# Re-laid orders of all engines and seven loads in flight, in a recommender tower with one-hot lookups

## The chip, the cores and the metric

One core of one Trainium2 chip. The metric is the device time of one execution in microseconds (us), the median of several runs.

## The reference, cut to what matters

A batch of 512 rows has 39 categorical ids each. Every id picks a row of 64 numbers from its field's table; only the sum of that row is used. All 741 products of two such sums, with 16 dense features, feed a three-layer tower in fp32.

```python
s = jnp.sum(x, axis=-1)              # x: (512, 39, 64), the looked-up rows
z = s[:, _ROW] * s[:, _COL]          # 741 pairs i < j
h = jnp.concatenate([z, dense_ctx], axis=1)
h = jnp.maximum(h @ W_top1 + b_top1, 0.0)   # 757 -> 512
h = jnp.maximum(h @ W_top2 + b_top2, 0.0)   # 512 -> 256
y = h @ W_top3                              # 256 -> 1
```

## The kernel before, in words

29 fields have small tables (8 or 10 blocks of 128 rows). They stand in eight groups of 4, 4, 4, 3, 4, 4, 4 and 2 fields. Their tables are loaded whole, in two halves per group (`load_tables(g, half)`), and DVE sums every table row (`sum_rows`, L569); for half of group 7 ACT does it (L306). The sums are split into three bf16 parts (`split_rows(k)`, for groups 2k and 2k + 1, L553 to L562, which releases `row_parts_ready`).

The lookup is done with matmuls. A **unit** is one or two matmuls whose result ACT turns into one-hot rows of two fields ("fields", L390, evicted at L284) or into block masks of two groups ("blocks", L400, evicted at L288). Units alternate between two pairs of the four banks of `h1_ps`; each unit from the third on waits until the unit two places before it is evicted, and runs one filling matmul on zeros first (`keep_warm`, L372). A blocks unit needs `block_query`, which DVE makes from the block digits (L635, L636), and the weights `block_w_sb`. `lookups(g)` (L414) multiplies the row parts with the one-hots, `keep_block(g)` (DVE, L587) masks the result, `collect(g)` (L426) gathers it into `turn_ps`, and ACT copies that to `sums_t` (`copy_small_sums`, L293).

The ten large tables are not loaded: POOL gathers their rows with 40 indirect DMAs (L252), DVE sums them in four portions (`sum_large`, L594), and `place(k)` (L435) adds them.

The 741 pairs stand in six chunks, worked off in seven steps. `select(n)` (L446) brings the left and right factor of each pair into `pair_ps`, ACT copies the left one (`copy_left`, L314), DVE multiplies (`multiply_pairs`, L606), and `layer1(n)` (L460) adds the chunk's product with `w1_sb` into `h1_ps`. `layer1(0)` uses the same banks as the units, so it waits until all 19 are evicted. Then `layer2` and `layer3` follow (L473, L484). `add_zeros(n)` (L377) are filling matmuls on zeros.

Each engine runs an order written out by hand; PE, ACT, DVE and POOL run in order, each waiting at an instruction until its semaphore is there. Loads are issued by SP (L200) in a written order; a load waits until the fourth before it has landed.

Of the kernel before, what the change touches and what calls it, by code (L numbers as in the profile page):

```python
# [48 lines left out]
def chunks_of_pairs():  # L49
# [5 lines left out]
    for n, f in enumerate(LARGE):  # L55
# [10 lines left out]
STAGES = 6  # L66


UNITS = [("fields", 0, 0), ("fields", 0, 2), ("blocks", 0), ("fields", 1, 0), ("fields", 1, 2), ("fields", 2, 0),
         ("fields", 2, 2), ("blocks", 1), ("fields", 3, 0), ("fields", 3, 2), ("fields", 4, 0), ("fields", 4, 2),  # L70
         ("blocks", 2), ("fields", 5, 0), ("fields", 5, 2), ("fields", 6, 0), ("fields", 6, 2), ("blocks", 3),
         ("fields", 7, 0)]
ONEHOTS_BY = [max(u for u, unit in enumerate(UNITS) if unit[:2] == ("fields", g)) + 1 for g in range(GROUPS)]
MASKS_BY = [UNITS.index(("blocks", g // 2)) + 1 for g in range(GROUPS)]

# [1 line left out]
F_ROW_BIAS, F_BLOCK_BIAS, F_STEP, F_BSTEP, F_DELTA, F_B2, F_W3, F_INT, F_SLOT = 0, 1, 2, 3, 4, 12, 14, 16, 18  # L77
F_ALL = F_SLOT + 4

B_ROWS = 64  # L80
# [4 lines left out]
def build(nc, gather_ids, row_ids, block_ids, tables, large, consts, coef, block_w, bconsts, selectors, w1, w2, dense_t,  # L85
          out):
    fp32, bf16, i32 = mybir.dt.float32, mybir.dt.bfloat16, mybir.dt.int32
    ALU, ACT, AX = mybir.AluOpType, mybir.ActivationFunctionType, mybir.AxisListType

    with ExitStack() as ctx:  # L90
# [102 lines left out]
        @block.sync  # L193
        def _(sp):
            issued = []

            def load(dst, src, loaded):
                if len(issued) >= 4:
                    sp.wait_ge(issued[-4], 16)
                sp.dma_start(dst, src).then_inc(loaded, 16)  # L200
                issued.append(loaded)

            def load_tables(g, half):
                cut = GROUP_FIRST[g] + GROUP_SIZE[g] // 2
                a, b = FIRST_BLOCK[(GROUP_FIRST[g], cut)[half]], FIRST_BLOCK[(cut, GROUP_FIRST[g + 1])[half]]
                load(tables_sb[:, a:b, :], tables[:, a:b, :], tables_loaded[g][half])

            def load_w1(c):
                load(w1_sb[:, c, :], w1[:, c, :], w1_loaded[c])

            def load_selectors(k, c0, c1):
                load(sel_sb[:, 2 * c0:2 * c1, :], selectors[:, 2 * c0:2 * c1, :], sel_loaded[k])

            sp.dma_start(gid_sb[:, :], gather_ids).then_inc(gid_loaded, 16)
            sp.dma_start(rid_sb[:, :], row_ids).then_inc(rid_loaded, 16)
            load_tables(0, 0)
            load_tables(0, 1)
            load(block_w_sb[0:B_ROWS, :], block_w, block_w_loaded)
            load_tables(1, 0)
            load_tables(1, 1)  # L220
            load_tables(2, 0)
            load(bconsts_sb[:, :], bconsts, bconsts_loaded)
            load_tables(2, 1)
            load_tables(3, 0)
            load_tables(3, 1)
            load_selectors(0, 0, 1)
            load_tables(4, 0)
            load_tables(4, 1)
            load_w1(0)
            load_tables(7, 0)  # L230
            load_tables(7, 1)
            for g in (5, 6):
                load_tables(g, 0)
                load_tables(g, 1)
            load_selectors(1, 1, 3)
            load_w1(1)
            load_w1(2)
            load_selectors(2, 3, CHUNKS)
            for c in range(3, CHUNKS):
                load_w1(c)  # L240
            load(w2_sb[:, :, :], w2, w2_loaded)
            for h in range(2):
                sp.wait_ge(y_ready, h + 1)
                sp.dma_start(out.rearrange("b a -> a b")[:, h * HALF:(h + 1) * HALF], y[:, h * HALF:(h + 1) * HALF])\
                  .then_inc(out_stored, 16)
            sp.wait_ge(out_stored, 32)
# [19 lines left out]
        def _(act):  # L266
# [11 lines left out]
            def evict_unit(u):  # L278
                bank = 2 * (u % 2)
                act.wait_ge(units_made, u + 1)  # L280
                if UNITS[u][0] == "fields":
                    _, g, j = UNITS[u]
                    f, n = GROUP_FIRST[g] + j, min(2, GROUP_SIZE[g] - j)
                    nc.scalar.activation(onehot[:, f:f + n, :], h1_ps[:, bank:bank + n, :], ACT.Relu,  # L284
                                         bias=consts_sb[:, F_ROW_BIAS:F_ROW_BIAS + 1]).then_inc(units_evicted, 1)
                else:
                    g = 2 * UNITS[u][1]
                    nc.scalar.activation(mask[:, g:g + 2, :], h1_ps[:, bank:bank + 2, :], ACT.Relu,  # L288
                                         bias=consts_sb[:, F_BLOCK_BIAS:F_BLOCK_BIAS + 1]).then_inc(units_evicted, 1)
# [48 lines left out]
                evict_unit(u)  # L338
            copy_small_sums(0, 4)
            evict_unit(15)  # L340
            evict_unit(16)
            copy_left(0)
            evict_unit(17)
            evict_unit(18)
            sum_rows(BY_SCALAR)
            copy_small_sums(1, 6)
            copy_left(1)
# [20 lines left out]
        def _(pe):  # L368
# [123 lines left out]
            lookups(0)  # L492
            lookups(1)
            unit(8)
            collect(0)
            collect(1)
            for u in range(9, 13):
                unit(u)
            lookups(2)
            lookups(3)  # L500
            unit(13)
# [5 lines left out]
            select(0)  # L507
            for u in range(16, 19):
                unit(u)
            pe.wait_ge(units_evicted, len(UNITS))  # L510
            lookups(4)
            lookups(5)
            pe.wait_ge(dense_loaded, 16)
            pe.wait_ge(sel_loaded[1], 16)
            layer1(0, lambda i: i == 0 and (collect(4), collect(5)) or i == 2 and select(1))
            layer1(1, lambda i: i == 0 and (lookups(6), lookups(7)) or i == 2 and (collect(6), collect(7)))
            select(2)
            add_zeros(6)
            pe.wait_ge(sel_loaded[2], 16)
            layer1(2, lambda i: i == 0 and (place(0), place(1)) or i == 2 and select(3))  # L520
            add_zeros(4)
            layer1(3, lambda i: i == 0 and select(4))
            layer1(4)
            pe.wait_ge(w2_loaded, 16)
# [15 lines left out]
        def _(dve):  # L540
# [87 lines left out]
            for j in range(4):  # L628
                nc.vector.tensor_scalar(slot_query[:, j, :], row_query[:, :], consts_sb[:, F_SLOT + j:F_SLOT + j + 1],
                                        None, ALU.mult).then_inc(slots_ready, 1)  # L630
            sum_rows(0, 0)
            sum_rows(0, 1)
            sum_rows(1, 0)
            dve.wait_ge(bid_loaded, 16)
            link(nc.vector.tensor_scalar(block_digit[:, :], bid_sb[:, :], 7, None, ALU.logical_shift_right))  # L635
            nc.vector.scalar_tensor_tensor(block_query[0:B_ROWS, :], block_digit[:, :],  # L636
                                           consts_sb[0:B_ROWS, F_BSTEP:F_BSTEP + 1],
                                           block_digit[:, :], ALU.add, ALU.mult).then_inc(block_query_ready, 1)
            sum_rows(1, 1)
            split_rows(0, (lambda: sum_rows(2, 0), lambda: None))  # L640
            keep_block(0)
            keep_block(1)
            sum_rows(2, 1)
            sum_rows(3, 0)
            sum_rows(3, 1)
            split_rows(1, (lambda: sum_rows(4, 0), lambda: None))
            keep_block(2)
            keep_block(3)
            sum_rows(4, 1)
            sum_rows(5, 0)  # L650
            multiply_pairs(0)
            sum_rows(5, 1)
            split_rows(2, (lambda: sum_rows(6, 0), lambda: None))
            keep_block(4)
            keep_block(5)
            sum_rows(6, 1)
            multiply_pairs(1)
            sum_rows(7, 1)
# [109 lines left out]
```

## Time and profile before

| | us |
|---|---|
| median of 3 runs | 87.6 (86.9 to 88.15) |
| the profiled execution's own time | 88.22 |
| its span in the trace | 86.4 |
| busy: PE, DVE, ACT, POOL | 68.1, 44.5, 36.3, 38.3 |
| mean granted clock of PE | 0.921 of full |

The span is what the engines' records cover; the execution's own time is 1.8 us more. PE shows the largest share of busy time (79%), but that holds filling matmuls and two stretches at the lower clock. 13.1 MB are moved, 152 GB/s over the span, nearly all in its first half.

### The profile page before, as it was taken

Reading aid. Unit: us, or ns where it says so; the run is one execution under the profiler, and the core shown is the slowest. Engines: PE = TensorE matmul, PEld = TensorE weight load, DVE = VectorE, ACT = ScalarE, POOL = GpSimd, SP = SyncE. Lnnn points to the kernel's source line nnn. Section 1 sums busy time; section 2 is a strip of 40 time slices with the busy share of each in tenths; the row PEclk is TensorE's granted clock in tenths of the full one; section 3 lists DMA queues with packets and bytes.
Section 4 is the critical chain, followed back from the end, with each engine's and each line's share of the span. In section 5 each row is a group of like instructions: output and inputs, shape, how many; then the busy total and the mean of one; then the engine's idle time right before and its main releaser. Section 6 shows DMA issues by size and latency. Waiting matters only on the chain.

```text
span 86.4 us, 834 instructions
## 1 busy us (share of the span) xinstructions
PE 68.1 (79%) x255; PEld 30.9 (36%) x255; DVE 44.5 (52%) x85; ACT 36.3 (42%) x71; POOL 38.3 (44%) x44
## 2 busy tenths in 40 slices
PE   4996108989973947307999589999999999999991
PEld 1342002212211312003342143343547885738840
DVE  5596597703997961896800979430262302512120
ACT  0696403799894598991022002222020313213201
POOL 0587778778777877777787774000000000000000
PEclk9999975579999999995558999999999999999999
DMA  1999999699988999777841111000000000000000
GB/s 14 274 322 301 379 339 353 183 300 332 360 279 224 393 395 371 230 235 223 284 150 29 20 30 30 4 0 0 0 0 0 0 0 0 8 0 0 0 0 0
DMA packets 5930, 13.10 MB, mean 152 GB/s; under 512 B 1555, under 2 KB 2069, under 8 KB 5926
## 3 DMA queue, kind: packets, MB, share of 16 engines
q1 hardware_dynamic: 4260, 11.52, 39.1%
q0 software_dynamic: 1280, 1.31, 6.7%
q10 hardware_dynamic: 386, 0.21, 0.9%
q8 instruction: 2, 0.03, 0.1%
q14 instruction: 2, 0.02, 0.0%
HBM read 13.04 MB, written 0.00 MB: 151 GB/s over the span
## 4 chain that ended last, share of the span: by engine, by line
PE 56%; DVE 14%; ACT 9%; DMA 9%; issue 7%; SPq 3%; DVEq 0%
PE h_ps L460 26%; DMA tables_sb<-tables 9%; DVE row_sums L569 7%; ACT onehot L284 5%; PE look_ps L473 4%; PE h_ps L390 4%; PE pair_ps L446 3%; PE h_ps L372 3%; PE h_ps L377 2%; ACT left L314 2%; PE look_ps L414 2%; PE turn_ps L426 2%; PE pair_ps L473 2%; PE turn_ps L473 2%; DVE masked L587 2%
## 5 line engine op out<-in xcount | busy, mean ns | idle before, releaser
L252 POOL DMA_INDIRECT gathered<-large,gid_sb x40 | 38.1, 953 | 14.2 <-issue 11.9
L460 PE MATMUL h_ps<-z,w_sb 128*128 128x512 f32 (+3 forms) x64 | 26.0, 537 | 0.9 <-DVE z L606 0.6
L569 DVE TENSOR_REDUCE row_sums<-tables_sb 128x16 f32<-128x1024 f32 (+3 forms) x15 | 18.7, 1256 | 3.0 <-DMA tables_sb<-tables 3.0
L284 ACT ACTIVATE onehot<-h_ps,consts_sb 128x1024 bf16<-128x1024 f32 (+1 forms) x15 | 16.0, 1085 | 4.4 <-PE h_ps L390 4.4
L460 PEld LDWEIGHTS h_ps<-z,w_sb 128*128 128x128 f32 (+2 forms) x64 | 12.1, 203 | 9.3 <-issue 5.6
L606 DVE TENSOR_TENSOR z<-pair_ps,left 128x512 f32<-128x512 f32 (+2 forms) x7 | 4.3, 615 | 20.0 <-ACT left L314 20.0
L390 PE MATMUL h_ps<-slot_query,row_w 128*128 128x512 bf16 x29 | 9.9, 431 | 0.0
L372 PE MATMUL h_ps<-zeros 128*128 128x512 bf16 x17 | 7.4, 434 | 2.0 <-ACT onehot L284 2.0
L314 ACT ACTIVATE left<-pair_ps 128x512 f32<-128x512 f32 (+1 forms) x7 | 3.7, 535 | 10.8 <-PE pair_ps L446 10.8
L414 PE MATMUL look_ps<-onehot,row_parts 128*32 128x512 bf16 x16 | 1.8, 443 | 6.4 <-issue 4.2
L372 PE MATMUL turn_ps<-zeros 128*128 128x512 bf16 x18 | 5.8, 499 | 1.2 <-DVE zeros L616 1.2
L288 ACT ACTIVATE mask<-h_ps,consts_sb 128x1024 bf16<-128x1024 f32 x4 | 4.5, 1115 | 4.7 <-PE h_ps L400 4.7
L400 PE MATMUL h_ps<-block_query,block_w_sb 128*128 128x512 bf16 x8 | 2.8, 436 | 4.2 <-DVE block_query L636 4.2
L293 ACT ACTIVATE sums_t<-turn_ps 128x512 bf16<-128x512 f32 x3 | 1.8, 594 | 9.8 <-PE turn_ps L426 9.8
L587 DVE TENSOR_TENSOR masked<-look_ps,mask 128x512 bf16<-128x512 f32 x4 | 2.8, 692 | 5.8 <-PE look_ps L414 5.8
L372 PEld LDWEIGHTS h_ps<-zeros 128*128 128x128 bf16 x17 | 1.7, 100 | 8.8 <-ACT onehot L284 7.2
L446 PE MATMUL pair_ps<-sums_t,sel_sb 128*128 128x512 bf16 (+1 forms) x16 | 3.8, 326 | 1.1 <-ACT sums_t L293 1.1
L377 PE MATMUL h_ps<-zeros 128*128 128x512 bf16 x18 | 4.5, 379 | 0.0
L320 ACT ACTIVATE h<-h_ps 128x256 f32<-128x256 f32 x4 | 1.5, 384 | 6.3 <-PE h_ps L460 6.3
L390 PEld LDWEIGHTS h_ps<-slot_query,row_w 128*128 128x128 bf16 x29 | 3.0, 105 | 2.9 <-issue 1.2
L614 DVE TENSOR_SCALAR h<-h_ps 128x256 f32<-128x256 f32 x4 | 1.7, 425 | 4.5 <-PE h_ps L460 4.5
L298 ACT ACTIVATE sums_t<-turn_ps 128x256 bf16<-128x256 f32 (+1 forms) x3 | 1.4, 455 | 5.8 <-PE turn_ps L435 5.8
(53 smaller groups left out, 60.7 us busy)
## 6 DMA issues: line engine op xcount, KB each, us to landing
tables_sb<-tables SPq DMA_DIRECT2D x6, 640.0 KB, 7.0
tables_sb<-tables SPq DMA_DIRECT2D x7, 512.0 KB, 6.3
w_sb<-w SPq DMA_DIRECT2D x6, 256.0 KB, 4.4
gathered<-large,gid_sb POOLq DMA_INDIRECT x40, 4.7
tables_sb<-tables SPq DMA_DIRECT2D x2, 320.0 KB, 5.8
w_sb<-w SPq DMA_DIRECT2D x1, 512.0 KB, 4.0
rid_sb<-row_ids SPq DMA_DIRECT2D x1, 256.0 KB, 2.9
tables_sb<-tables SPq DMA_DIRECT2D x1, 256.0 KB, 4.7
```

What stands on the lines that cost most here:

```text
L252: pool.indirect_dma_start(out=gathered[:, t, n, :], out_offset=None, in_=large[n], in_offset=bass.IndirectOffsetOnAxis(ap=gid_sb[:, k:k + ...
L284: nc.scalar.activation(onehot[:, f:f + n, :], h1_ps[:, bank:bank + n, :], ACT.Relu, bias=consts_sb[:, F_ROW_BIAS:F_ROW_BIAS + 1]).then_inc ...
L288: nc.scalar.activation(mask[:, g:g + 2, :], h1_ps[:, bank:bank + 2, :], ACT.Relu, bias=consts_sb[:, F_BLOCK_BIAS:F_BLOCK_BIAS + 1]).then_i ...
L314: nc.scalar.activation(left[:, n % 2, 0:len(chunks) * w], pair_ps[:, 0, 0:len(chunks) * w], ACT.Copy)\
L372: nc.tensor.matmul(bank, zeros[:, 0:P], zeros[:, :], start=True, stop=True)
L377: nc.tensor.matmul(h1_ps[:, k % 4, :], zeros[:, 0:P], zeros[:, :], start=False, stop=False, skip_group_check=True)
L390: last = nc.tensor.matmul(h1_ps[:, bank + n, :], row_w[:, g, :], slot_query[:, j + n, :], start=True, stop=True)
L446: last = nc.tensor.matmul(pair_ps[:, side, i * w:(i + 1) * w], sel_sb[:, 2 * c + side, :], sums_t[:, stage, at:at + w], start=True, stop=True)
L460: last = nc.tensor.matmul(h1_ps[:, m, at:at + w], w1_sb[0:rows, c, m * P:(m + 1) * P], z[0:rows, c, at:at + w], start=(c == 0), stop=(c == ...
L473: last = nc.tensor.matmul(h2_ps(h, m), w2_sb[:, k, m * P:(m + 1) * P], h1[:, k, cols], start=(k == 0), stop=(k == HIDDEN1 // P - 1), skip_ ...
L569: step(nc.vector.tensor_reduce(row_sums[:, f0:f1, 0:blocks], tables_sb[:, a:b, :].rearrange("p (f c) d -> p f c d", c=blocks), op=ALU.add, ...
L587: nc.vector.tensor_tensor(masked[0:rows, g % 4, :], look(g)[0:rows, :], mask[0:rows, g, :], ALU.mult)\
```

## The change

Nothing is computed differently; the orders are.

- Units: the four blocks units move from places 2, 7, 12 and 17 (counted from 0) to 4, 9, 14 and 18; the fields units keep their order.
- Loads: up to seven in flight instead of four; `block_w` is second; the tables of groups 2 to 4 follow each other; `w1` chunk 0 and half 1 of group 7 move behind group 5's tables.
- DVE: block digits and query come after the first table sum instead of the third; a table sum stands before `keep_block(0)`; `split_rows(1)` and `split_rows(2)` have no table sum between their steps any more.
- ACT: `copy_left(0)` comes before the eviction of unit 16 instead of after it.
- PE: unit 9 comes before the first collects; the wait for all evictions comes after `lookups(4)` and `(5)`; two filling matmuls are put before `layer1(1)`, two are taken away before `layer1(2)` and four before `layer1(3)`.

```diff
@@ -66,10 +66,10 @@
 STAGES = 6
 
 
-UNITS = [("fields", 0, 0), ("fields", 0, 2), ("blocks", 0), ("fields", 1, 0), ("fields", 1, 2), ("fields", 2, 0),
-         ("fields", 2, 2), ("blocks", 1), ("fields", 3, 0), ("fields", 3, 2), ("fields", 4, 0), ("fields", 4, 2),
-         ("blocks", 2), ("fields", 5, 0), ("fields", 5, 2), ("fields", 6, 0), ("fields", 6, 2), ("blocks", 3),
-         ("fields", 7, 0)]
+UNITS = [("fields", 0, 0), ("fields", 0, 2), ("fields", 1, 0), ("fields", 1, 2), ("blocks", 0), ("fields", 2, 0),
+         ("fields", 2, 2), ("fields", 3, 0), ("fields", 3, 2), ("blocks", 1), ("fields", 4, 0), ("fields", 4, 2),
+         ("fields", 5, 0), ("fields", 5, 2), ("blocks", 2), ("fields", 6, 0), ("fields", 6, 2), ("fields", 7, 0),
+         ("blocks", 3)]
 ONEHOTS_BY = [max(u for u, unit in enumerate(UNITS) if unit[:2] == ("fields", g)) + 1 for g in range(GROUPS)]
 MASKS_BY = [UNITS.index(("blocks", g // 2)) + 1 for g in range(GROUPS)]
 
@@ -195,8 +195,8 @@
             issued = []
 
             def load(dst, src, loaded):
-                if len(issued) >= 4:
-                    sp.wait_ge(issued[-4], 16)
+                if len(issued) >= 7:
+                    sp.wait_ge(issued[-7], 16)
                 sp.dma_start(dst, src).then_inc(loaded, 16)
                 issued.append(loaded)
 
@@ -214,25 +214,23 @@
             sp.dma_start(gid_sb[:, :], gather_ids).then_inc(gid_loaded, 16)
             sp.dma_start(rid_sb[:, :], row_ids).then_inc(rid_loaded, 16)
             load_tables(0, 0)
+            load(block_w_sb[0:B_ROWS, :], block_w, block_w_loaded)
             load_tables(0, 1)
-            load(block_w_sb[0:B_ROWS, :], block_w, block_w_loaded)
             load_tables(1, 0)
             load_tables(1, 1)
-            load_tables(2, 0)
             load(bconsts_sb[:, :], bconsts, bconsts_loaded)
-            load_tables(2, 1)
-            load_tables(3, 0)
-            load_tables(3, 1)
-            load_selectors(0, 0, 1)
-            load_tables(4, 0)
-            load_tables(4, 1)
-            load_w1(0)
-            load_tables(7, 0)
-            load_tables(7, 1)
-            for g in (5, 6):
+            for g in (2, 3, 4):
                 load_tables(g, 0)
                 load_tables(g, 1)
+            load_selectors(0, 0, 1)
+            load_tables(7, 0)
+            load_tables(5, 0)
+            load_tables(5, 1)
+            load_w1(0)
             load_selectors(1, 1, 3)
+            load_tables(6, 0)
+            load_tables(6, 1)
+            load_tables(7, 1)
             load_w1(1)
             load_w1(2)
             load_selectors(2, 3, CHUNKS)
@@ -338,10 +336,9 @@
                 evict_unit(u)
             copy_small_sums(0, 4)
             evict_unit(15)
-            evict_unit(16)
             copy_left(0)
-            evict_unit(17)
-            evict_unit(18)
+            for u in range(16, 19):
+                evict_unit(u)
             sum_rows(BY_SCALAR)
             copy_small_sums(1, 6)
             copy_left(1)
@@ -492,10 +489,12 @@
             lookups(0)
             lookups(1)
             unit(8)
+            unit(9)
             collect(0)
             collect(1)
-            for u in range(9, 13):
-                unit(u)
+            unit(10)
+            unit(11)
+            unit(12)
             lookups(2)
             lookups(3)
             unit(13)
@@ -507,18 +506,18 @@
             select(0)
             for u in range(16, 19):
                 unit(u)
-            pe.wait_ge(units_evicted, len(UNITS))
             lookups(4)
             lookups(5)
+            pe.wait_ge(units_evicted, len(UNITS))
             pe.wait_ge(dense_loaded, 16)
             pe.wait_ge(sel_loaded[1], 16)
             layer1(0, lambda i: i == 0 and (collect(4), collect(5)) or i == 2 and select(1))
+            add_zeros(2)
             layer1(1, lambda i: i == 0 and (lookups(6), lookups(7)) or i == 2 and (collect(6), collect(7)))
             select(2)
-            add_zeros(6)
+            add_zeros(4)
             pe.wait_ge(sel_loaded[2], 16)
             layer1(2, lambda i: i == 0 and (place(0), place(1)) or i == 2 and select(3))
-            add_zeros(4)
             layer1(3, lambda i: i == 0 and select(4))
             layer1(4)
             pe.wait_ge(w2_loaded, 16)
@@ -629,30 +628,32 @@
                 nc.vector.tensor_scalar(slot_query[:, j, :], row_query[:, :], consts_sb[:, F_SLOT + j:F_SLOT + j + 1],
                                         None, ALU.mult).then_inc(slots_ready, 1)
             sum_rows(0, 0)
-            sum_rows(0, 1)
-            sum_rows(1, 0)
             dve.wait_ge(bid_loaded, 16)
             link(nc.vector.tensor_scalar(block_digit[:, :], bid_sb[:, :], 7, None, ALU.logical_shift_right))
             nc.vector.scalar_tensor_tensor(block_query[0:B_ROWS, :], block_digit[:, :],
-                                           consts_sb[0:B_ROWS, F_BSTEP:F_BSTEP + 1],
-                                           block_digit[:, :], ALU.add, ALU.mult).then_inc(block_query_ready, 1)
+                                           consts_sb[0:B_ROWS, F_BSTEP:F_BSTEP + 1], block_digit[:, :], ALU.add,
+                                           ALU.mult).then_inc(block_query_ready, 1)
+            sum_rows(0, 1)
+            sum_rows(1, 0)
             sum_rows(1, 1)
             split_rows(0, (lambda: sum_rows(2, 0), lambda: None))
+            sum_rows(2, 1)
             keep_block(0)
             keep_block(1)
-            sum_rows(2, 1)
             sum_rows(3, 0)
             sum_rows(3, 1)
-            split_rows(1, (lambda: sum_rows(4, 0), lambda: None))
+            split_rows(1)
+            sum_rows(4, 0)
             keep_block(2)
             keep_block(3)
             sum_rows(4, 1)
             sum_rows(5, 0)
             multiply_pairs(0)
             sum_rows(5, 1)
-            split_rows(2, (lambda: sum_rows(6, 0), lambda: None))
+            split_rows(2)
             keep_block(4)
             keep_block(5)
+            sum_rows(6, 0)
             sum_rows(6, 1)
             multiply_pairs(1)
             sum_rows(7, 1)
```

## Rows read from the trace of the kernel before

**Rows 1.** The page: busy tenths of PE and its granted clock in 40 slices of 2.16 us

```profile
PE   4996108989973947307999589999999999999991
PEclk9999975579999999995558999999999999999999
```

**Rows 2.** The waits: engine line waited for: us in total, times, longest

```profile
PE h_ps L400 <- DVE block_query L636: 4.2, 1, 4.2
PE look_ps L414 <- issue: 4.2, 1, 4.2
```

**Rows 3.** The timeline, DVE, 6 to 16 us: start, us, instruction [idle before]

```profile
6.67 1.21 DVE L569 TENSOR_REDUCE row_sums<-tables_sb 128x16 f32<-128x1024 f32 x1
...
8.71 1.22 DVE L569 TENSOR_REDUCE row_sums<-tables_sb 128x16 f32<-128x1024 f32 x1 [0.84 <-DMA tables_sb<-tables]
...
10.89 1.22 DVE L569 TENSOR_REDUCE row_sums<-tables_sb 128x16 f32<-128x1024 f32 x1 [0.96 <-DMA tables_sb<-tables]
...
12.47 0.74 DVE L636 SCALAR_TENSOR_TENSOR block_query<-block_digit,consts_sb 64x512 bf16<-64x512 int32 x1
...
15.03 1.22 DVE L569 TENSOR_REDUCE row_sums<-tables_sb 128x16 f32<-128x1024 f32 x1 [0.45 <-DMA tables_sb<-tables]
```

**Rows 4.** The timeline, DVE and PE, 35 to 40 us, before the second stall's end

```profile
35.47 1.47 DVE L569 TENSOR_REDUCE row_sums<-tables_sb 128x20 f32<-128x1280 f32 x1
...
37.09 1.48 DVE L569 TENSOR_REDUCE row_sums<-tables_sb 128x20 f32<-128x1280 f32 x1
...
39.11 0.24 DVE L562 TENSOR_TENSOR row_parts<-row_rest,row_parts 128x80 bf16<-128x80 f32 x1
...
39.46 0.62 PE L414 MATMUL look_ps<-onehot,row_parts 128*32 128x512 bf16 x4 [4.24 <-issue]
```

**Rows 5.** The timeline, first to second step of layer 1, 40 to 49 us

```profile
40.43 2.08 PE L460 MATMUL h_ps<-z,w_sb 122*128 122x512 f32 x2
...
46.83 0.60 ACT L314 ACTIVATE left<-pair_ps 128x512 f32<-128x512 f32 x1 [2.83 <-PE pair_ps L446]
...
47.45 0.69 DVE L606 TENSOR_TENSOR z<-pair_ps,left 128x512 f32<-128x512 f32 x1 [4.60 <-ACT left L314]
...
48.20 1.12 PE L460 MATMUL h_ps<-z,w_sb 128*128 128x512 f32 x2 [0.55 <-DVE z L606]
```

**Rows 6.** The timeline: evictions of units on ACT, and a short pause of PE

```profile
7.51 1.11 ACT L284 ACTIVATE onehot<-h_ps,consts_sb 128x1024 bf16<-128x1024 f32 x1 [0.72 <-PE h_ps L390]
...
18.31 2.12 ACT L284 ACTIVATE onehot<-h_ps,consts_sb 128x1024 bf16<-128x1024 f32 x2 [0.17 <-PE h_ps L390]
...
27.26 0.40 PE L414 MATMUL look_ps<-onehot,row_parts 128*32 128x512 bf16 x4 [1.61 <-DVE row_parts L562]
```

**Rows 7.** Busy time by stretch: window, length, engines, granted clock, DMA share, GB/s

```profile
0.00:14.00 14.00, 7.79 (x25) 2.89 (x26) 10.19 (x18) 6.05 (x12) 8.97 (x13) 0.92 0.88 278
...
20.00:24.00 4.00, 3.79 (x22) 1.14 (x21) 3.25 (x5) 3.59 (x5) 3.09 (x4) 1.00 0.95 347
24.00:28.00 4.00, 2.08 (x14) 0.56 (x13) 3.32 (x7) 2.81 (x3) 2.88 (x4) 1.00 0.81 241
28.00:34.00 6.00, 4.50 (x19) 1.50 (x17) 3.95 (x4) 4.50 (x5) 4.68 (x5) 1.00 1.01 398
```

**Rows 8.** The timeline: a masking, a split's first and last step

```profile
20.75 0.69 DVE L587 TENSOR_TENSOR masked<-look_ps,mask 128x512 bf16<-128x512 f32 x1 [3.84 <-PE look_ps L414]
...
48.91 0.19 DVE L553 CAST row_parts<-row_sums 128x60 bf16<-128x60 f32 x1
...
49.64 0.22 DVE L562 TENSOR_TENSOR row_parts<-row_rest,row_parts 128x60 bf16<-128x60 f32 x1
```

**Rows 9.** The tile tables_sb: ACT's sums, ns min/median/max, first and last start

```profile
L306 ACT ACTIVATE tables_sb<-tables_sb x10: 252/260/272, 36.7 to 38.9; 128x64 f32<-128x64 f32 x10
```

**Rows 10.** The timeline: the last of 40 gathers on POOL, the last large sum on DVE

```profile
51.89 0.95 POOL L252 DMA_INDIRECT gathered<-large,gid_sb  x1 [0.31 <-issue]
...
73.35 0.54 DVE L594 TENSOR_REDUCE large_sums<-gathered 128x6 f32<-128x384 f32 x1
```

## The prediction

> **What bounds the kernel now.** I began with the slices of the page [rows 1]: PE is the busiest engine, but it has two holes, in slices 5 and 6 and in slices 17 and 18, and behind each of them the granted clock falls from full speed (2.4 GHz) to half (1.2 GHz) for about three slices. So I asked the waits how long these holes are: 4.2 us each [rows 2]. The first ends with DVE's block query, the second, whose releaser the view doesn't name, with a lookup. The timeline says why. Hole 1: PE's third unit is the blocks unit, and its query is made on DVE only after three table sums, two of which wait for their loads; it is ready at 13.2 us [rows 3]. Hole 2: `lookups(4)` needs `split_rows(2)`, which ends at 39.35, because two table sums of 1.5 us stand before and inside it [rows 4], and the first of them stands behind `multiply_pairs(0)`. From `layer1(1)` at 48.20 us on [rows 5] the clock is full and PE has hardly a hole, up to the end of the span at 86.4. So the kernel is a head of 48.2 us in which waits decide, and a tail of 38.2 us in which PE does. The loads matter only in the head.
>
> **The tail: no change.** Its order on PE differs in filling matmuls alone: six become two before `layer1(1)` plus four before `layer1(2)`, and the four before `layer1(3)` go. The step behind each still waits for its product on DVE (`z_ready`), so I cost them at nothing: what they covered becomes waiting. If a fill delays a ready step, it costs 0.2 us apiece; the four that go could give back that much. Of the tail's other inputs the gathers are the slowest: POOL starts the last at 51.9 us [rows 10], it is summed at 73.35 before and would be summed about 62 after, so even 5 us from start to landing leaves room. The tail stays 38.2 us, and all depends on when `layer1(1)` starts.
>
> **The head, step by step.** I lay the new orders out with measured durations: a table sum back to back costs 1.13 us (8 + 8 blocks), 1.4 (10 + 10) or 0.6 (8); a masking 0.6; a split from first to last step 0.95 to 1.05 [rows 8]; an eviction on ACT 1.0 to 1.05, since it is ACT and not PE that paces the units at full clock [rows 6].
>
> 1. *Block query.* DVE's first sum starts at 6.67 [rows 3] and ends at 7.85; the two digit steps cost 1.1 us together, so the query is there at 9.1, not 13.2. The first blocks unit is now the fifth, which ACT's pace asks for at about 10.7. Hole 1 is gone, units 0 to 7 are evicted by 15.8, and the clock should not fall.
> 2. *First split.* The sums of groups 0 and 1 still wait for their loads, which land in the order of issue: 10.89 for the first half of group 1 [rows 3], 12.4 for the second. The half 0 of group 2 has the same bytes ahead of it, but no longer waits for a slot: 14.3 instead of 15.03 [rows 3]. So the sum runs 14.3 to 15.5 and the parts are ready at 16.2. PE has waited since 14.6, 1.6 us. A pause of 1.6 us in the old trace [rows 6] brought no fall of the clock.
> 3. *Second split.* DVE runs on without a wait: one sum to 17.4, two maskings to 18.6, sums of group 3 to 20.4, the split to 21.5. Before, PE's unit 8 and ACT had waited for this until 27.2. PE reaches `lookups(2)` at 21.6, after unit 12, so PE and DVE are level here.
> 4. *First product.* DVE: sum to 22.9, maskings to 24.1, sums to 25.6 and 27.0. PE: collects to 24.5, unit 14 evicted from 25.1 to 26.2, copy of the sums to 26.7, `select(0)` to 27.3; ACT copies the left factor to 28.2, after unit 15; the product is ready at 28.9. DVE waits 1.2 us here, the only place where the chain goes over PE and ACT.
> 5. *Third split.* One sum to 30.3, split to 31.35. The sum that stood inside it is gone (1.4 us). Units 16 to 18 are evicted by 31.3, so both arrive together. Lookups, then `layer1(0)` at 31.9 instead of 40.43 [rows 5]: 8.5 us earlier.
> 6. *Layer 1, step 0.* Before, 40.43 to ACT's copy at 46.83 is 6.4 us, all at half clock [rows 1, 5]. At full clock it is 3.2, plus 0.6 in which collects wait for maskings: 3.8. From that copy to `layer1(1)` it is 1.37 as before [rows 5]. ACT's ten sums, 0.25 us each [rows 9], run 31.3 to 33.8 beside it and don't delay `select(1)` at 35.0. `layer1(1)` starts at 31.9 + 3.8 + 1.4 = 37.05, against 48.20.
>
> That is 11.15 us less: 8.5 from the earlier start, 2.6 from the clock.
>
> **Are the loads there in time?** This cost isn't seen in the old trace, so I bound it. By 14 us 3.89 MB were moved (14 us at 278 GB/s [rows 7]). Up to the second half of group 5, which the third split needs at 28.9, there are 8.32 MB with the gathers of that time. From the load before each landing to DVE's start there is about 1.1 us between byte count and semaphore. With four in flight the stretches at a slot shortage ran at 241 GB/s and the well fed ones at 347 and 398 [rows 7]. With seven I take 347: the 4.43 MB take 12.8 us, landing 27.9, one microsecond early; group 4's halves at 20.8 and 23 are 0.6 and 1 us early, group 5's first half 0.6 late, in DVE's pause of step 4. At 398 nothing waits. At 270 the landing is 31.5, 2.6 late. So the loads are close behind the chain everywhere, and the depth does decide something: 0 to 2.6 us, I take 0.3 for small slips.
>
> The Trainium skill, "DMA: Bandwidth & Descriptors", section Specifications, gives about 358 GB/s as the HBM limit of a core. The stretch at 398 [rows 7] is above it, so here the trace doesn't agree; by the page's figure the landing would be an estimated 27.5, and the sum would not change.
>
> **Sum.** Span 86.4 - 11.15 + 0.3 = 75.55; with the 1.82 us around it 77.4, against 88.22 of the profiled execution. That one lies 0.6 above the median of 87.6, so on the median's scale: **76.8 us**.
>
> **Rivals.**
>
> *A. The depth gives nothing.* If landing times go by bytes as before, group 5's second half lands near 31 (33.06 before, less 0.58 MB that moved behind it), 2.2 us late. 78.9 us. For it: the share of the DMA engines was already 0.81 in the slowest stretch [rows 7]. Against it: the rate there was 241, not 350.
>
> *B. The seven share.* If loads in flight divide the engines among them, the first halves land together near 10 us; the query comes at 11.3, the first split at 18, and all behind it is 2 us late: 78.8. Against it: with four in flight the landings came one after another, 1.5 us apart for 0.5 MB [rows 3]. The Trainium skill ("DMA: Bandwidth & Descriptors", section Queues, rings and completion order) says that each engine takes descriptors in ring order but that completion isn't first in, first out; the trace shows order held at the times of rows 3.
>
> *C. The clock falls anyway.* Pauses of 1.6, 1.0 and 1.4 us remain (steps 2, 4, 5), in a stretch where PE is only partly busy. If it falls before `layer1(0)`, step 6 costs what it did: 2.6 to 3 us more, 79.6. Against it: from 24 to 28 us PE was busy for half the time at full clock [rows 7].
>
> *D. Slower.* The deep queue lowers the total rate, the gathers' packets and seven loads hindering each other. The table halves then set the whole head. Group 5's second half reaches `layer1(0)` 3.0 us later by steps 4 and 5; a result 2% slower needs it at 39.2 if the clock falls too, which is 4.43 MB in 24 us, 184 GB/s. It decides below that; at 170 GB/s: 91. The worst fed stretch above had 241.
>
> *E. No change.* The order of DVE hides another wait that I've missed and gives back 9 us; I know none.
>
> **Chances.** Forecast 0.62 (76.8, own range 75.5 to 78); A and B together 0.16 (78.9); C 0.13 (79.6); D 0.02; E 0.03; the rest, 0.04, a still shorter head. The range, 75.3 to 79.9, takes in A to C and the spread of runs of 0.6 us either side; the top allows little for A and C together. Faster by over 2% is everything but D and E and a bit of doubt: 0.94; within 2%, which is about what a measurement of this kernel tells from no change, 0.04; slower 0.02.
>
> **What the profile after would show.** Right: no half clock anywhere before the end of the kernel; `block_query` at 9.1; split ends at 16.2, 21.5 and 31.4; `layer1(0)` at 31.9 and `layer1(1)` at 37.05; tail 38.2; DMA near 350 GB/s from 14 to 35 us, with its end about 37. Wrong: a table sum that waits for its load after 16 us (A); the first sum starting after 9 us (B); half clock between 27 and 37 us (C); a `place` that waits for a gather would show the tail's assumption wrong.

## The result, and the profile after

The changed kernel takes 77.19 us (median of 4 runs, 76.94 to 79.71) against 87.27 us for the kernel before, measured beside it: ratio 0.882, 95% interval 0.873 to 0.892. The profiled execution took 76.94 us, its span 75.1 us. One of the four executions had a mean granted clock of 0.978 instead of 1.0 and took 79.71 us; the ratio leaves it out, and the clock comes back below because an experiment turns on it.

The page after, busy tenths of PE, DMA share and GB/s in 40 slices, now of 1.88 us. There is no line of the granted clock, as it never fell:

```profile
PE   3999577859796494599959969979999999999990
DMA  0799999999999999999611120111100000000000
GB/s 5 206 349 253 397 373 381 374 384 388 367 402 382 369 387 387 359 370 373 222 22 34 23 35 17 35 17 35 17 0 0 0 0 9 0 0 0 1 0 1
```

PE's low digits in the middle of [rows 1] are gone: between the first slice and the last its lowest digit is 4. The DMA share has no dip from slice 3 to slice 19. The waits (engine, line, waited for: us in total, times, longest) answer to [rows 2]:

```profile
PE look_ps L411 <- DVE row_parts L561: 2.9, 3, 1.3
DVE row_sums L568 <- DMA tables_sb<-tables: 0.8, 2, 0.6
```

No wait for the block query is left, and the longest wait for a lookup's parts is 1.3 us instead of 4.2. The timeline of DVE, with the steps of the prediction in order (answers to [rows 3] and [rows 4]):

```profile
8.27 0.74 DVE L633 SCALAR_TENSOR_TENSOR block_query<-block_digit,consts_sb 64x512 bf16<-64x512 int32 x1
...
13.80 1.22 DVE L568 TENSOR_REDUCE row_sums<-tables_sb 128x16 f32<-128x1024 f32 x1
...
15.44 0.24 DVE L561 TENSOR_TENSOR row_parts<-row_rest,row_parts 128x80 bf16<-128x80 f32 x1
...
20.55 0.30 DVE L561 TENSOR_TENSOR row_parts<-row_rest,row_parts 128x70 bf16<-128x70 f32 x1
...
27.70 0.69 DVE L605 TENSOR_TENSOR z<-pair_ps,left 105x512 f32<-105x512 f32 x1 [1.28 <-ACT left L312]
...
30.57 0.28 DVE L561 TENSOR_TENSOR row_parts<-row_rest,row_parts 128x80 bf16<-128x80 f32 x1
```

And PE, from the third split to the second step of layer 1 (answers to [rows 5]):

```profile
30.90 0.40 PE L411 MATMUL look_ps<-onehot,row_parts 128*32 128x512 bf16 x4 [1.31 <-DVE row_parts L561]
...
31.44 1.13 PE L457 MATMUL h_ps<-z,w_sb 122*128 122x512 f32 x2
...
36.71 1.12 PE L457 MATMUL h_ps<-z,w_sb 128*128 128x512 f32 x2
```

Layer 1 starts at 31.44 instead of 40.43 (9.0 us), its second step 5.27 us later instead of 7.77 (2.5 us), and the tail takes 38.4 us instead of 38.2. The stretches (length, busy time of PE, PEld, DVE, ACT, POOL, granted clock, DMA share, GB/s) answer to [rows 7]:

```profile
20.00:24.00 4.00, 3.01 (x17) 0.96 (x18) 3.91 (x7) 3.40 (x4) 3.09 (x4) 1.00 1.04 386
24.00:28.00 4.00, 2.87 (x14) 1.04 (x12) 2.62 (x3) 3.42 (x5) 2.85 (x4) 1.00 1.05 381
28.00:34.00 6.00, 3.95 (x18) 1.56 (x19) 5.30 (x9) 5.71 (x24) 4.71 (x5) 1.00 1.03 371
```

From 14 to 24 us the head is now made of DVE, which is busy for 3.91 of the last 4 of these. From 24 to 28 us it is busy for 2.62 of 4: there it waits 1.28 us for the left factor, which comes over PE and ACT.

### The profile page after: what moved, and what is told of

The parts are those of the page before. It is cut to its first block, busy times and chain, and to the rows that moved or that the text cites. A ratio compares the mean times of both kernels' runs of the same rounds, so it can differ in the third digit from the quotient of the medians.

```text
span 75.1 us, 822 instructions
## 1 busy us (share of the span) xinstructions
PE 62.5 (83%) x248; PEld 29.3 (39%) x251; DVE 44.9 (60%) x85; ACT 35.8 (48%) x71; POOL 38.2 (51%) x44
## 4 chain that ended last, share of the span: by engine, by line
PE 47%; DVE 19%; DMA 12%; ACT 10%; SPq 5%; issue 5%; DVEq 0%
PE h_ps L457 24%; DMA tables_sb<-tables 12%; PE look_ps L470 5%; DVE row_sums L568 5%; DVE masked L586 5%; ACT left L312 4%; DVE z L605 4%; SPq L200 4%; PE pair_ps L443 3%; ACT onehot L282 3%; PE pair_ps L470 2%; PE turn_ps L470 2%; PE turn_ps L423 2%; PE look_ps L481 2%; PE look_ps L411 2%
## 5 line engine op out<-in xcount | busy, mean ns | idle before, releaser
L250 POOL DMA_INDIRECT gathered<-large,gid_sb x40 | 38.0, 951 | 14.3 <-issue 11.9
L457 PE MATMUL h_ps<-z,w_sb 128*128 128x512 f32 (+3 forms) x64 | 23.8, 500 | 1.4 <-issue 0.6
L282 ACT ACTIVATE onehot<-h_ps,consts_sb 128x1024 bf16<-128x1024 f32 (+1 forms) x15 | 15.5, 1082 | 2.5 <-PE h_ps L387 1.7
L457 PEld LDWEIGHTS h_ps<-z,w_sb 128*128 128x128 f32 (+2 forms) x64 | 11.3, 190 | 8.9 <-issue 4.8
L369 PE MATMUL h_ps<-zeros 128*128 128x512 bf16 x17 | 6.5, 385 | 2.9 <-ACT onehot L282 2.6
L387 PE MATMUL h_ps<-slot_query,row_w 128*128 128x512 bf16 x28 | 8.2, 379 | 0.0
L369 PEld LDWEIGHTS turn_ps<-zeros 128*128 128x128 bf16 x18 | 2.2, 129 | 4.7 <-issue 2.9
L470 PE MATMUL look_ps<-h,w_sb 128*128 128x256 f32 x16 | 3.8, 382 | 0.0
L374 PE MATMUL h_ps<-zeros 128*128 128x512 bf16 x13 | 3.5, 379 | 0.1
```

The costliest lines, as they stand in the source:

```text
L250: pool.indirect_dma_start(out=gathered[:, t, n, :], out_offset=None, in_=large[n], in_offset=bass.IndirectOffsetOnAxis(ap=gid_sb[:, k:k + ...
L369: nc.tensor.matmul(bank, zeros[:, 0:P], zeros[:, :], start=True, stop=True)
L387: last = nc.tensor.matmul(h1_ps[:, bank + n, :], row_w[:, g, :], slot_query[:, j + n, :], start=True, stop=True)
L457: last = nc.tensor.matmul(h1_ps[:, m, at:at + w], w1_sb[0:rows, c, m * P:(m + 1) * P], z[0:rows, c, at:at + w], start=(c == 0), stop=(c == ...
L470: last = nc.tensor.matmul(h2_ps(h, m), w2_sb[:, k, m * P:(m + 1) * P], h1[:, k, cols], start=(k == 0), stop=(k == HIDDEN1 // P - 1), skip_ ...
```

## The experiments

Each was timed beside the kernel before, whose medians were 86.9 to 87.5 us. For single executions I give time and mean granted clock.

### What the depth of loads does: two runs

Four loads in flight in the changed kernel:

```diff
-                if len(issued) >= 7:
-                    sp.wait_ge(issued[-7], 16)
+                if len(issued) >= 4:
+                    sp.wait_ge(issued[-4], 16)
```

> The changed kernel with four loads in flight instead of seven; its load order stays. My account: the second half of group 5 lands 1.5 to 2.6 us after DVE wants it (28.3 us in the changed kernel), so the span goes from 75.1 to between 76.6 and 77.7, and DVE's table sums show waits for loads between 16 and 30 us. Rival, the depth gives nothing and the orders do all: at most 0.4 us, no such waits.

78.26 us, ratio 0.895 (0.885 to 0.906), span 76.2. The medians and the profiled spans are 1.1 us above those of the changed kernel; but two of the four executions had a clock of 0.978, and the two at 1.0, 77.64 and 77.98, are 0.4 to 1.0 above those of the changed kernel at 1.0. So the depth is worth 0.4 to 1.1 us. The rival is out by the waits for loads, which it said would not be there, and barely by the time; my price was too high. The waits, two stretches, and PE at the first lookups and at layer 1:

```profile
DVE row_sums L568 <- DMA tables_sb<-tables: 2.8, 5, 0.9
```

```profile
24.00:28.00 4.00, 2.54 (x11) 0.95 (x12) 3.20 (x4) 3.08 (x4) 3.03 (x4) 1.00 0.98 331
28.00:34.00 6.00, 3.98 (x21) 1.34 (x21) 4.72 (x10) 6.00 (x23) 4.53 (x5) 1.00 0.95 332
```

```profile
17.03 0.40 PE L411 MATMUL look_ps<-onehot,row_parts 128*32 128x512 bf16 x4 [1.51 <-DVE row_parts L561]
...
32.63 1.12 PE L457 MATMUL h_ps<-z,w_sb 122*128 122x512 f32 x2
```

DVE waits 2.0 us more for loads. The rate is 331 GB/s where the old order of loads had 241 [rows 7] and seven in flight have 371 to 381. But the time isn't lost where I expected it. Four of the five waits stand before the first split is done: the first lookups start 1.3 us later (17.03 instead of 15.74), and layer 1 is 1.2 us later. The fifth, 0.80 us for the first half of group 5, is absorbed by the pause before the first product, which shrinks from 1.28 to 0.58 us. For the second half of group 5, on which my price rested, DVE did not wait. Nor do the 1.3 us stand clear of what executions with seven in flight differ by: in their traces of the changed kernel and its variants with the same start, the first lookups begin between 15.3 and 17.7 us.

The old kernel with seven in flight (the same two lines, the other way round):

> The old kernel with seven loads in flight, nothing else. My account: both holes of PE stay, since the block query still waits for the sums of the first three halves and the first product for ACT; no load was the last to arrive where the old chain was decided, so the span stays at 86.4 within 0.3 us. Rival, the loads are what bounded it: 2 us or more less, and a shorter second hole.

87.11 us, ratio 0.997 (0.992 to 1.002): no change that can be told (0.7 us less at most), although the loads ran well:

```profile
PE look_ps L414 <- issue: 4.1, 1, 4.1
PE h_ps L400 <- issue: 2.2, 1, 2.2
```

```profile
24.00:28.00 4.00, 2.19 (x14) 0.73 (x14) 3.35 (x7) 2.14 (x3) 2.98 (x4) 1.00 1.04 394
```

394 GB/s instead of 241, and hole 2 is still 4.1 us. Hole 1 is 2.2 us in this trace instead of 4.2, which I had not expected. The profiled execution was the fastest of the ten, with a span of 84.7, outside my 0.3 us, while the median stayed. So the depth is worth 0.7 us at most before the orders are mended, and 0.4 to 1.1 us after. The order of the loads was never changed alone; what it is worth isn't shown.

### What hole 1 is worth: two runs

The block digits and the list of units of the change, alone in the old kernel (in the other run the reverse, in the changed kernel):

```diff
-UNITS = [("fields", 0, 0), ("fields", 0, 2), ("blocks", 0), ("fields", 1, 0), ("fields", 1, 2), ("fields", 2, 0),
+UNITS = [("fields", 0, 0), ("fields", 0, 2), ("fields", 1, 0), ("fields", 1, 2), ("blocks", 0), ("fields", 2, 0),
...
             sum_rows(0, 0)
-            sum_rows(0, 1)
-            sum_rows(1, 0)
             dve.wait_ge(bid_loaded, 16)
...
+            sum_rows(0, 1)
+            sum_rows(1, 0)
```

> The old kernel with two edits of the change: the block digits and query after DVE's first sum, and the new list of units. My account: hole 1 and its half clock go, but the first splits then wait for loads that four in flight bring late (group 4 at 23.5 us), so only 1.5 us of the 4 us hole come through, hole 2 and its half clock stay: span 84.9, 84 to 85.5. Rival, the parts add up: 4 us less, 82.4.

84.34 us, ratio 0.965 (0.957 to 0.974), 3.1 us less by the medians. My account missed: four of the five executions have spans from 81.8 to 82.8, outside my 84 to 85.5 and around the rival's 82.4. Only the profiled one, at 84.8, lies where I put it; it is the longest of the five. DVE in it:

```profile
24.05 1.49 DVE L569 TENSOR_REDUCE row_sums<-tables_sb 128x20 f32<-128x1280 f32 x1 [1.75 <-DMA tables_sb<-tables]
```

The wait for group 4's load is where I put it in this trace, but the times don't divide cleanly between it and the clock, whose mean went from 0.938 to 0.979 in the five. How much each gives stays open.

> The changed kernel with the old list of units, and block digits and query after the third sum again. My account: the query is ready near 13 us, PE stands still for 4 us, its clock falls, the units run at 1.3 us each, and the first lookups move from 15.7 to about 20 us; nothing else can take that back now, so the span grows by 3 to 5 us, to 78 to 80. Rival, the hole is worth what it is worth in the old kernel (see the run with these two edits alone): 1.5 us.

80.57 us, ratio 0.924 (0.915 to 0.933), span 78.4: 3.3 us more, as expected, with a hole of 3.7 us. So hole 1 with its clock is worth about 3 us in either kernel, and this run's rival (1.5) is out. The hole:

```profile
13.20 1.01 PE L397 MATMUL h_ps<-block_query,block_w_sb 128*128 128x512 bf16 x2 [3.68 <-issue]
```

### The clock of layer 1 alone

```diff
             for u in range(16, 19):
                 unit(u)
+            pe.wait_ge(masked_ready, 3)
+            keep_warm(19, look_ps[:, :])
             pe.wait_ge(units_evicted, len(UNITS))
```

> The old kernel with 19 filling matmuls on zeros in its second hole, just before the lookups of group 4, so that PE is busy for 4.1 of the 4.2 us. It prices the clock alone. My account: no half clock from 39 to 46 us, the first step of layer 1 starts as before at 40.4, the second starts 2.6 us earlier, span 83.8. Rival, the waits between ACT, DVE and PE hide the clock: less than 1 us.

85.29 us, ratio 0.975 (0.963 to 0.986), 2.2 us less by the medians, spans from 82.6 to 84.4 around the 83.8 expected. Its first and second step of layer 1:

```profile
40.93 1.12 PE L460 MATMUL h_ps<-z,w_sb 122*128 122x512 f32 x2
...
46.19 1.12 PE L460 MATMUL h_ps<-z,w_sb 128*128 128x512 f32 x2 [0.55 <-DVE z L608]
```

5.26 us between them instead of 7.77, the same as in the changed kernel. PE works on zeros here in place of the pause, and nothing else is changed, so the 2.6 us that I gave to the clock are shown to be the clock's (2.5).

### Three orders undone in the changed kernel

```diff
-            split_rows(1)
-            sum_rows(4, 0)
+            split_rows(1, (lambda: sum_rows(4, 0), lambda: None))
...
-            split_rows(2)
+            split_rows(2, (lambda: sum_rows(6, 0), lambda: None))
```

> The changed kernel with a table sum between the steps of the second and third split again, as before. My account: the second split is ready 1.4 us later, of which 0.6 come through to the first product, the third another 1.4 us later, and layer 1 starts 2 us later: span 77.1, 76.6 to 77.4. Rival, DVE is busy anyway and only the order changes: within 0.3 us.

One execution at clock 1.0 took 78.45 us, 1.3 to 1.5 above those of the changed kernel at 1.0; three at 0.978 took 80.3 to 80.7. Layer 1 began at 33.30 instead of 31.44 in the profiled one, before its clock fell: 1.9 us later, near the 2 expected. The rival is out.

```diff
-            copy_left(0)
-            for u in range(16, 19):
-                evict_unit(u)
+            evict_unit(16)
+            copy_left(0)
+            evict_unit(17)
+            evict_unit(18)
```

> The changed kernel with ACT's copy of the left factor behind the eviction of unit 16 again. My account: DVE already waits 1.3 us for that copy and will wait 1.0 us more, so the third split and layer 1 come 1.0 us later: span 76.1. Rival, the evictions end at the same time and layer 1 waits for them too: within 0.3 us.

81.34 us, ratio 0.935 (0.924 to 0.946): 4.2 us more, four times my price, in all four executions (clock 0.956 to 0.957). The PE clock line of its page, and PE around the third lookup:

```profile
PEclk9999999999999999555799999999999999999999
```

```profile
32.56 0.62 PE L412 MATMUL look_ps<-onehot,row_parts 128*32 128x512 bf16 x4 [2.81 <-issue]
...
33.53 2.08 PE L458 MATMUL h_ps<-z,w_sb 122*128 122x512 f32 x2
...
41.17 1.12 PE L458 MATMUL h_ps<-z,w_sb 128*128 128x512 f32 x2
```

The lookup is 1.7 us late, not 1.0, since the eviction of unit 16 itself waits 0.4 us for PE and then stands ahead of the copy. That makes the pause 2.8 us instead of 1.3, the clock falls to half in it (at 31.7 us), and the first step of layer 1 takes 7.64 us again instead of 5.27.

```diff
-            add_zeros(2)
...
-            add_zeros(4)
+            add_zeros(6)
...
+            add_zeros(4)
```

> The changed kernel with the filling matmuls of layer 1 as before: none before the second step, six before the third, four before the fourth. My account: all of them cover waits for products, so the span stays at 75.1 within 0.2 us. Rival, they delay ready work: up to 1 us more.

77.13 us in the one execution at clock 1.0, inside the 76.94 to 77.20 of the changed kernel: nothing that one execution shows, as expected. Three executions at 0.978 took 78.5 to 79.6. In the profiled one the half clock ran from 31.8 to 35.2 us, ahead of every fill that was edited, so the edit is not its cause.

### The clock as a matter of luck, and how it may be taken out

So the changed kernel loses its full clock in some executions: in 1 of 4 itself, in 2 of 4 with four loads in flight, and in 3 of 4 each with the fills back, with the sums inside the splits, and with the last sum early (below). The time then is 0.9 to 2.9 us above the kernel's fastest. Not all of that is the clock's: a mean of 0.978 over 77 us is about 3.4 us at half clock, which can cost 1.7 us at most (my estimate). PE's waits in the profiled executions that fell (fills back; sums inside the splits; last sum early, with DVE's wait before it), and the stretch ahead of `lookups(4)` with the fills back:

```profile
31.11 0.40 PE L411 MATMUL look_ps<-onehot,row_parts 128*32 128x512 bf16 x4 [1.42 <-DVE row_parts L561]
```

```profile
32.76 0.40 PE L411 MATMUL look_ps<-onehot,row_parts 128*32 128x512 bf16 x4 [2.54 <-DVE row_parts L561]
```

```profile
15.76 1.22 DVE L568 TENSOR_REDUCE row_sums<-tables_sb 128x16 f32<-128x1024 f32 x1 [1.52 <-DMA tables_sb<-tables]
...
17.69 0.61 PE L411 MATMUL look_ps<-onehot,row_parts 128*32 128x512 bf16 x4 [3.34 <-DVE row_parts L561]
```

```profile
28.00:31.00 3.00, 1.13 (x5) 0.21 (x3) 2.86 (x6) 3.00 (x6) 2.35 (x3) 1.00 1.01 378
```

The falls began at 31.8, 34.2 and 17.8 us, behind these waits. The third is another case than the first two: a load that came late held up the first split, PE stood still for 3.3 us, and the half clock came on top of that delay.

To see whether PE's pauses are behind the falls I filled two of the three long ones, 0.8 us before the first lookups and 1.3 us before `lookups(4)`. The third, 1.14 us before `select(0)`, stayed; the expectation calls the two filled ones the longest, which they aren't:

```diff
+            keep_warm(3, turn_ps[:, :])
             lookups(0)
...
+            pe.wait_ge(masked_ready, 3)
+            keep_warm(6, look_ps[:, :])
             lookups(4)
```

> The changed kernel with filling matmuls in its two longest pauses of PE: three before the first lookups (pause 0.8 us) and six before the lookups of group 4 (pause 1.3 us). In the runs so far the changed kernel and its near variants had a mean granted clock of 1.0 in some executions and 0.978 in the others, which were 1.5 to 2.5 us longer. My account: a stretch in which PE is busy for less than half the time lets the clock fall in some executions, so here all or nearly all show 1.0, and the time is that of the undisturbed ones, 77.2 within 0.3 us. Rival, the fall comes from something else than these pauses: as many executions with 0.978 as before. Rival, the fills delay ready lookups: 0.3 us or more on top.

77.07 us, ratio 0.888 (0.883 to 0.894), six executions from 76.89 to 77.67, none with a mean clock below 0.999. The changed kernel's stretch ahead of `lookups(4)`:

```profile
28.00:31.00 3.00, 1.13 (x8) 0.32 (x8) 2.71 (x6) 3.00 (x6) 2.32 (x3) 1.00 1.01 375
```

and the filled one's:

```profile
28.00:31.00 3.00, 2.44 (x12) 0.99 (x11) 2.60 (x5) 3.00 (x4) 2.28 (x3) 1.00 0.99 368
```

PE is busy for 1.13 of 3 us in the one and 2.44 in the other; the best time is the same. None of the six fell, but against the changed kernel's 1 of 4 that alone shows little. The whole set shows more. Of the kernels without hole 1, those with a pause of about 1.3 us or more ahead of `lookups(4)` in the trace fell in 16 of 24 executions (the five named and the one with the left copy late). With it filled, or 0.3 and 0.6 us long in the two versions below with the selection early, none of 14 did. So the pauses are the likely cause; they are not shown to be. The filled kernel ran on another chip than the variants, and which of the two fills counts wasn't separated.

### Two versions that go further

The sum of group 7 before the second product, and the first copy, selection and left copy each before the next unit:

```diff
+            sum_rows(7, 1)
             multiply_pairs(1)
-            sum_rows(7, 1)
...
-            for u in range(2, 15):
+            for u in range(2, 14):
                 evict_unit(u)
             copy_small_sums(0, 4)
-            evict_unit(15)
+            evict_unit(14)
             copy_left(0)
-            for u in range(16, 19):
+            for u in range(15, 19):
...
             unit(14)
-            unit(15)
             pe.wait_ge(sel_loaded[0], 16)
             select(0)
+            unit(15)
```

These three ran beside each other, on another chip than the variants above; the kernel before took 86.91 us there (85.94 to 88.17).

> The changed kernel with DVE's sum of group 7 before the second product instead of after it. In the trace of the changed kernel DVE waits 0.5 us before that product, the load is long there, and PE waits 0.8 us for the split behind it. My account: the product 0.3 us later, the lookups of group 6 0.7 us earlier, span 74.4. Rival, the later product decides: 0.3 us more.

76.50 us in the one execution at clock 1.0, 0.4 below the best of the changed kernel; the three at 0.977 or 0.978 took 77.9 to 78.7. In the expected direction, but one execution doesn't settle 0.7 us. The profiled one is the case of the late load above.

> The changed kernel with the first copy of sums before the eviction of unit 14, the first selection before unit 15 on PE, and the copy of the left factor before the eviction of unit 15. My account: it closes DVE's 1.3 us wait for the first product and 0.5 us of ACT's, and layer 1 starts about 1.1 us earlier: span 74.0, 73.9 to 74.5. Rival, the evictions behind it end later by what the copies take: no gain.

75.79 us (75.47 to 75.83), ratio 0.876 (0.869 to 0.882), span 74.0 as expected, and the clock at 1.0 in all four. The ratio's interval overlaps with the changed kernel's (0.873 to 0.892), so the gain rests on the trace: DVE's wait before the first product is gone, and layer 1 starts at 30.50 instead of 31.44.

> Both of the edits above. My account: they act in different places and add up: span 73.3. Rival, the sum of group 7 then waits for its load, or the two share one slack: no better than the better of the two.

75.07 us (74.69 to 75.33), ratio 0.870 (0.862 to 0.877), span 72.9, below every execution of the version before it, which ran beside it: the early sum is worth 0.7 us here, as was expected of it alone. The two add up. Its first product and its first two steps of layer 1:

```profile
26.07 0.68 DVE L605 TENSOR_TENSOR z<-pair_ps,left 105x512 f32<-105x512 f32 x1
...
30.03 1.13 PE L457 MATMUL h_ps<-z,w_sb 122*128 122x512 f32 x2
...
35.38 1.13 PE L457 MATMUL h_ps<-z,w_sb 128*128 128x512 f32 x2 [0.27 <-DVE z L605]
```

The product is 1.6 us and layer 1 1.4 us earlier than in the changed kernel, and the product starts without a wait.

## Why the prediction was right, and where it missed

| step | said | in the trace after |
|---|---|---|
| block query ready | 9.1 | 9.0 |
| first split ready | 16.2 | 15.7 |
| second split ready | 21.5 | 20.9 |
| first product ready | 28.9 | 28.4 |
| third split ready | 31.35 | 30.85 |
| layer 1, first step | 31.9 | 31.4 |
| layer 1, second step | 37.05 | 36.7 |
| tail | 38.2 | 38.4 |
| span | 75.55 | 75.1 |

**The chain** held at each step within 0.6 us, and both holes are closed. Undoing the cure of hole 1 costs 3.3 us; of the orders that closed hole 2, the splits cost 1.3 to 1.5 us when undone and the left copy 4.2. The new place of unit 9, of the sum before `keep_block(0)` and of the wait for all evictions was not tested alone. The half microsecond that the steps of the head are early comes from one term: I let the first half of group 2 land at 14.3 us, and it was there by 13.8. The term for small slips, 0.3 us, had the wrong sign: the loads ran at 371 to 386 GB/s, not 347, and after 13.8 us DVE waited for none in this trace. Another execution can differ here; the one with the late load above did.

**The number** is nearer than its parts. For a profiled execution the prediction has 77.4 us, and 76.94 was measured. It then takes off 0.6 us, because the old kernel's profiled execution lay that much above its median; but the profiled execution of the changed kernel was the fastest of its four, 0.25 us below the median. The two errors have opposite signs, so that 76.8 lies only 0.4 us under the median of 77.19 is partly luck: with the span right, the same working would have said 76.3.

**The clock.** 2.6 us was said for step 6, and 2.5 measured twice, in the changed kernel and with hole 2 merely filled. Its working has two slips that cancel. Of the 6.4 us that it calls all at half clock, the last 1.0 was at full clock again (half clock until 45.8 us); at full clock that makes 3.7 us instead of 3.2. And PE waited about 0.2 us for the maskings before the collects, not 0.6. Together that is the 3.9 us measured, against 3.8.

**The depth.** The bounds of 0 to 2.6 us held the 0.4 to 1.1 measured, but by luck: they were worked out for the second half of group 5, and with four in flight DVE did not wait for that one; the loss came before the first split was done. Rival A's price, 2.2, stood on the same half and was at least twice too high. Rival B is out for the changed kernel: the first sum started at 6.69 us, as before. What the prediction held against it, landings 1.5 us apart, isn't in [rows 3]: the sums there that waited for a load start 2.2 us apart and more, and as DVE takes its sums in order they can't show the order of landing.

**The rate.** From 14 to 34 us the loads and gathers moved 371 to 386 GB/s. The Trainium skill, "DMA: Bandwidth & Descriptors", section Bandwidth, says that with both cores of the HBM domain streaming each gets about 358 GB/s. This program runs on one core, and its trace is above that figure, so the 358 that the prediction compared with did not bind here.

**Rival C** was the step that I judged worst. That its price met the one execution that fell (79.6 said, 79.71 measured) is luck as far as can be told: the price stands for a first step of layer 1 wholly at half clock, while that execution had about 3.4 us of it, 1.7 us at most, and was 2.5 us slower. It has no trace, so where its clock fell and what else was late stay open. The chance of 0.13 came from a single pause of 1.6 us without a fall and a half-busy stretch at full clock; but a fall happens in some executions and not in others, in 1 of 4 here and in 11 of 16 of four near variants. It is no case beside the forecast but a second time of the same kernel. One trace can't show that.

**The tail.** The fills cost nothing that the one execution at full clock shows, as said. The gathers never held it up; the 0.2 us more lie between the second and third step of layer 1 (7.89 us against 7.72) and elsewhere, and I did not follow them.

## What to carry to other kernels

Where engines run in written orders, lay the new order out with durations from the trace, engine by engine, and price a resource such as the load depth only at the places where something then waits for it: here it was worth 0.7 us at most in the old order and 0.4 to 1.1 us in the new one. A late copy costs more than its place in the queue when the pause that it makes lets PE's clock fall. A kernel that is near such a fall has two times, so repeat it before comparing, and try to fill its pauses: the fills here did not raise the time.

## What the runs showed of the hardware

- With the left copy late, all four executions had a mean granted clock of 0.956 or 0.957; in the profiled one PE stood still for 2.8 us before layer 1 and the clock fell in that pause.
- Two traces with nearly the same stretch ahead of `lookups(4)`, PE busy for 1.13 of 3 us in both and pauses of 1.3 and 1.4 us at its end, part there: in the one the clock stayed full, in the other it fell to half from 31.8 to 35.2 us. A pause of 1.6 us in the trace of before brought no fall [rows 6].
- A fall cost 2.4 us at the start of layer 1 (5.27 to 7.64 us for its first step), where fp32 products follow.
- Seven loads in flight moved 371 to 386 GB/s from 14 to 34 us on one core, four in the same order 331 to 365.
- The same order of loads doesn't land at the same times in every execution: the first lookups, which wait for five table halves, began at 15.3 us in one trace and at 17.7 in another.
